# FFN attention scores: ScalarE copies one half of each group to SBUF, and VectorE takes its maxima there

**Profile.** How to read it: one execution, slowest core, us unless ns; L and a number is a source line. 1 busy time by engine, 2 the same in 40 slices (tenths; PEclk the granted TensorE clock), 3 DMA queues, 4 the chain that set the end, 5 groups by cost and what they waited for, 6 DMA issues and landing times.

```text
span 699.0 us, 21022 instructions; the slowest of 8 cores (690.4 to 699.0 us)
## 1 busy us (share of the span) xinstructions
PE 613.5 (88%) x9230; PEld 361.3 (52%) x9230; DVE 422.6 (60%) x776; ACT 309.9 (44%) x577; POOL 95.9 (14%) x214
## 2 busy tenths in 40 slices
...
## 3 DMA queue, kind: packets, MB, share of 16 engines
...
## 4 chain that ended last, share of the span: by engine, by line
PE 72%; DVE 16%; ACT 5%; issue 4%; POOL 2%; POOLq 0%; ACTq 0%; DVEq 0%
PE banks L1143 36%; PE banks L1149 33%; DVE row_max L1093 8%; ACT probs L887 4%; PE banks L1345 2%; PE banks L1288 1%; DVE context_t L1117 1%; DVE v_full L1078 1%; DVE context_t L1115 1%; POOL node_t L762 1%; DVE v_full L1075 1%; DVE probs L1114 0%; DVE v_full L1082 0%; POOL node_t L765 0%; ACT context_t L910 0%
## 5 line engine op out<-in xcount | busy, mean ns | idle before, releaser
L1093 DVE TENSOR_REDUCE row_max<-banks 128x4 f32<-128x1024 f32 (+1 forms) x144 | 160.9, 1170 | 90.0 <-PE banks L1143 89.8
L887 ACT ACTIVATE probs<-banks 128x1024 f32<-128x1024 f32 (+1 forms) x160 | 145.1, 936 | 92.5 <-PE banks L1143 91.2
L1143 PE MATMUL banks<-q_heads,k_heads 32*128 32x256 f32 (+1 forms) x1152 | 90.7, 426 | 16.3 <-ACT probs L887 10.5
L1143 PE MATMUL banks<-k_heads,q_heads 32*128 32x256 f32 (+1 forms) x1152 | 80.7, 406 | 13.0 <-ACT k_heads L838 7.1
L1143 PEld LDWEIGHTS banks<-q_heads,k_heads 32*128 32x128 f32 (+1 forms) x1152 | 54.5, 192 | 47.3 <-ACT probs L887 24.7
L1143 PEld LDWEIGHTS banks<-k_heads,q_heads 32*128 32x128 f32 x1152 | 55.6, 195 | 37.5 <-issue 16.5
L754 POOL TENSOR_TENSOR neg_max<-row_max,zeros 128x8 fp32r<-128x8 f32 (+1 forms) x72 | 16.4, 228 | 413.7 <-DVE row_max L1093 413.6
L1126 DVE TENSOR_TENSOR n_tok<-probs 128x512 f32<-128x512 f32 x48 | 33.2, 692 | 55.8 <-PE banks L1143 28.9
L1143 PE MATMUL banks<-probs,v_full 128*32 128x256 f32 x768 | 53.2, 397 | 0.4 <-issue 0.4
L1143 PE MATMUL banks<-max_rows,pick_max 8*128 8x512 f32 (+1 forms) x320 | 49.7, 596 | 0.0
L1149 PE MATMUL banks<-edge_t,w_n 128*32 128x256 f32 x768 | 48.2, 386 | 1.3 <-DVE row_max L1093 1.1
...
## 6 DMA issues: line engine op xcount, KB each, us to landing
...
```

The lines of the kernel that those rows point to most:

```text
L887: done(act.activation(probs_of(b, j, g, p)[0:rows, :, 0:kt, :] .rearrange("p c k t -> p c (k t)"), psum[0:rows, b0:b0 + 2, 0:kt * T], ACT. ...
L1093: done(dve.reduce_max(maxima, scores, AX_X, negate=True), "max_taken", a)
L1143: return nc.tensor.matmul(bank_ap, lhs, rhs, start=start, stop=stop, **kw)
```

**Timings so far.**

| | us |
|---|---|
| median of two runs | 698.61 (697.28 to 699.95) |
| the profiled execution, its own time | 700.76 |
| span of its slowest core | 699.0 |
| spans of its eight cores | 690.4 to 699.0 |
| busy: TensorE | 613.5 (88%) |
| busy: VectorE | 422.6 (60%) |
| busy: ScalarE | 309.9 (44%) |
| busy: GpSimd | 95.9 (14%) |

**Task.**

```python
def _mha(q, k, v, wq, wk, wv, wo):          # d = 256, H = 8, dh = 32, S = 256
    qh = (q @ wq).reshape(B, S, H, dh)
    kh = (k @ wk).reshape(B, S, H, dh)
    vh = (v @ wv).reshape(B, S, H, dh)
    scores = jnp.einsum('bqhd,bkhd->bhqk', qh, kh) / jnp.sqrt(jnp.asarray(dh, q.dtype))
    attn = jax.nn.softmax(scores, axis=-1)
    ctx = jnp.einsum('bhqk,bkhd->bqhd', attn, vh).reshape(B, S, d)
    return ctx @ wo
nodes = {-1: inputs}
for c in range(NUM_NOD):                     # six nodes
    ...
    q = ew[c, 0] * (nodes[in_q] @ We[eq] + be[eq])
    k = ew[c, 1] * (nodes[in_k] @ We[ek] + be[ek])
    v = ew[c, 2] * (nodes[in_v] @ We[ev] + be[ev])
    o = _mha(q, k, v, Wq[c], Wk[c], Wv[c], Wo[c])
    nodes[c] = act_w[c] * o + q
```

**Modification.** A new step CP in each FFN group lets ScalarE copy the second half of the group's scores (two banks, 128x1024) into a new SBUF buffer, `late_scores`, one for each of the two samples in flight. The second MX of the group reads that buffer in place of the banks, so the banks of this half wait for CP and no longer for MX. CP waits for the scores and for the last maximum that read the buffer. The whole ORDER, attention stages included, is another one, and so are the banks in it.

```diff
     if k in ("S", "ST"):
-        return [("MX" if k == "S" else "EX", b, j, key[3], p) for p in range(2)]
+        return [("MX" if k == "S" else "EX", b, j, key[3], 0), ("CP" if k == "S" and j >= FFN0 else "MX" if k == "S" else "EX", b, j, key[3]) + ((1,) if k == "ST" or j < FFN0 else ())]
...
+def last_copied(b, j, g):
+
+    if g:
+        return b, j, g - 1
+    old = (b - SLOTS, LAST) if j == FFN0 else stage_before(b, j)
+    return (*old, last_group(old[1])) if old[0] >= 0 else None
...
-MR1.1 ST1.1.0@4 QH0.2.1 QH0.2.0 S0.2.0@0 EX1.1.0.1 EX1.1.0.0 S0.2.1@4 MX0.2.0.1 MX0.2.1.0 FU16@2 MX0.2.1.1 PV1.1.0@3
...
+S1.2.1@4 CP1.2.0 MX1.2.0.0 Q0.3@2 MX1.2.0.1 V0.3@0 MX1.2.1.0 CP1.2.1 NM1.2.0 MX1.2.1.1 QB0.3 VE0.3 V1.2@1 NM1.2.1
...
+        late_scores = [sb(f"late_scores{s}", [P, 2, 2 * T]) for s in range(SLOTS)]
...
+            elif k == "CP":
+
+                g = a[3]
+                act.wait_ge(sem["scores_ready"], reached(a, "scores_ready", ("S", b, j, g)))
+                if last_copied(b, j, g):
+
+                    act.wait_ge(sem["max_taken"], reached(a, "max_taken", ("MX",) + last_copied(b, j, g) + (1,)))
+                b0 = BANK["S", b, j, g][2]
+                done(act.activation(late_scores[s][:, :, :], psum[:, b0:b0 + 2, :], ACT.Copy), "scores_copied", a)
...
                 g, p = a[3:]
-                dve.wait_ge(sem["scores_ready"], reached(a, "scores_ready", ("S", b, j, g)))
+                if p and j >= FFN0:
+                    dve.wait_ge(sem["scores_copied"], reached(a, "scores_copied", ("CP", b, j, g)))
+                else:
+                    dve.wait_ge(sem["scores_ready"], reached(a, "scores_ready", ("S", b, j, g)))
...
-                    scores = psum[:, b0:b0 + 2, :].rearrange("p c (q t) -> p (c q) t", q=QT)
+                    scores = (late_scores[s][:, :, :] if p and j >= FFN0 else psum[:, b0:b0 + 2, :]
+                              ).rearrange("p c (q t) -> p (c q) t", q=QT)
                 done(dve.reduce_max(maxima, scores, AX_X, negate=True), "max_taken", a)
...
-                events += [(name, reader) for reader in bank_readers(old, i)]
+                events += [("scores_copied" if reader[0] == "CP" else name, reader) for reader in bank_readers(old, i)]
```

More of the change, by code:

```diff
@@ L240 @@
[L240 to L269, removed]
@@ L275 @@
-EX1.6.0.1 PA1.6.0.0 PS0.7.1 LNN2.0 ST1.6.1@0 RC0.7.1 PA1.6.0.1 PV1.6.0@7 EX1.6.1.0 NR0.7.1 PS1.6.0 EX1.6.1.1 OB0.7.1
-PA1.6.1.0 RC1.6.0 PV1.6.1@5 PA1.6.1.1 NR1.6.0 PS1.6.1 TR2.0@4 RC1.6.1 FA0 OB1.6.0@7 NR1.6.1 TRE2.0 Q2.0@6 LNS0.7
-OB1.6.1 QB2.0 LNP0.7 NE1.6.0 NE1.6.1 Q1.7@5 QI2.0 LNN0.7 QB1.7 FG0 V1.7@6 QH1.7.1 QH1.7.0 QC2.0 FX0 S1.7.1@0 VE1.7
-STORE0 S1.7.0@4 MX1.7.1.0 MX1.7.0.1 OA1.7@0 MX1.7.1.1 XB2.0 V2.0@1 MX1.7.0.0 NM1.7.1 LOADX3 QS2.0 K2.0@2 NM1.7.0 VE2.0
-QH2.0.1 MT1.7@1 MR1.7 KI2.0 ST1.7.0@4 LNS3.0 KC2.0 EX1.7.0.0 LNP3.0 KS2.0 EX1.7.0.1 PA1.7.0.1 ST1.7.1@4 KH2.0
@@ L280 @@
-PA1.7.0.0 PV1.7.0@2 EX1.7.1.0 PS1.7.0 EX1.7.1.1 PA1.7.1.0 RC1.7.0 PV1.7.1@1 PA1.7.1.1 PS1.7.1 NR1.7.0 S2.0.2@4 RC1.7.1
-LNN3.0 TR3.0@2 MX2.0.2.0 OB1.7.0 TRE3.0 MX2.0.2.1 Q3.0@2 NR1.7.1 S2.0.1@4 NM2.0.2 QB3.0 MX2.0.1.1 OB1.7.1 QI3.0
-MX2.0.1.0 K3.0@1 QC3.0 FA1 NM2.0.1 QS3.0 S2.0.3@4 K2.1@0 MX2.0.3.0 KI3.0 V3.0@2 KI2.1 KC3.0 MX2.0.3.1 QH3.0.1 KS3.0
-NM2.0.3 S2.0.0@4 VE3.0 MX2.0.0.1 KH3.0 MX2.0.0.0 S3.0.3@0 MX3.0.3.0 NM2.0.0 S3.0.1@4 MX3.0.3.1 MT2.0@0 K3.1@1 MR2.0
-MX3.0.1.0 KI3.1 NM3.0.3 S3.0.0@0 MX3.0.1.1 MX3.0.0.0 NM3.0.1 ST2.0.0@4 MX3.0.0.1 EX2.0.0.0 LNS1.7 NM3.0.0 S3.0.2@0
@@ L285 @@
-EX2.0.0.1 ST2.0.1@4 LNP1.7 MX3.0.2.1 MX3.0.2.0 PV2.0.0@2 EX2.0.1.0 LNN1.7 NM3.0.2 EX2.0.1.1 MT3.0@0 FG1 ST2.0.2@4
-MR3.0 PV2.0.1 EX2.0.2.0 FX1 SM2.0.0 EX2.0.2.1 SW2.0.0 STORE1 ST3.0.0@4 RC2.0.0 NR2.0.0 PV2.0.2@0 EX3.0.0.1 OB2.0.0@1
-EX3.0.0.0 XB3.0 ST2.0.3@4 V2.1@2 EX2.0.3.0 PV3.0.0@3 EX2.0.3.1 KH2.1 ST3.0.1@4 PV2.0.3 EX3.0.1.1 SM2.0.1 EX3.0.1.0
-SW2.0.1 VE2.1 ST3.0.2@4 RC2.0.1 NR2.0.1 PV3.0.1 EX3.0.2.0 OB2.0.1 SM3.0.0 EX3.0.2.1 SW3.0.0 ST3.0.3@4 XA2.0 RC3.0.0
-LNS2.1 PV3.0.2@1 EX3.0.3.0 NR3.0.0 V3.1@0 LNP2.1 EX3.0.3.1 LNN2.1 PV3.0.3 KH3.1 XB2.1 TR2.1@3 SM3.0.1 TRE2.1 OB3.0.0@2
@@ L290 @@
-SW3.0.1 VE3.1 Q2.1@3 RC3.0.1 QB2.1 NR3.0.1 QH2.1.1 OB3.0.1 QH2.1.0 S2.1.2@4 XA3.0 LNS3.1 S2.1.0@0 MX2.1.0.1 LNP3.1
-LNN3.1 MX2.1.2.1 TR3.1@2 XB3.1 MX2.1.2.0 TRE3.1 Q3.1@3 MX2.1.0.0 NM2.1.2 NM2.1.0 QB3.1 MT2.1@0 QH3.1.1 QH3.1.0
-S3.1.2@4 MR2.1 ST2.1.0@0 MX3.1.2.0 MX3.1.2.1 EX2.1.0.1 EX2.1.0.0 NM3.1.2 S3.1.0@4 ST2.1.1@0 MX3.1.0.1 EX2.1.1.0
-MX3.1.0.0 PV2.1.0@6 EX2.1.1.1 NM3.1.0 MT3.1@4 PV2.1.1 MR3.1 ST3.1.0@0 SM2.1.0 SW2.1.0 EX3.1.0.1 EX3.1.0.0 RC2.1.0
-ST3.1.1@0 PV3.1.0@4 NR2.1.0 EX3.1.1.0 EX3.1.1.1 PV3.1.1 ST3.1.2@0 SM3.1.0 SW3.1.0 OB2.1.0@6 EX3.1.2.0 EX3.1.2.1
@@ L295 @@
-RC3.1.0 ST3.1.3@0 PV3.1.2@5 NR3.1.0 EX3.1.3.0 EX3.1.3.1 PV3.1.3 OB3.1.0@4 SM3.1.1 SW3.1.1 ST2.1.2@0 RC3.1.1 EX2.1.2.0
-NR3.1.1 EX2.1.2.1 OB3.1.1 PV2.1.2@5 XA3.1 ST2.1.3@0 LNS3.2 EX2.1.3.1 EX2.1.3.0 LNP3.2 PV2.1.3 LNN3.2 SM2.1.1 SW2.1.1
-TR3.2@4 TRE3.2 RC2.1.1 OA3.2@7 NR2.1.1 OB2.1.1 UE3.2.1 UE3.2.0 K3.2@5 XA2.1 LNS2.2 V3.2@6 KH3.2 LNP2.2 LNN2.2 Q3.2@5
-VE3.2 TR2.2@7 QB3.2 TRE2.2 OA2.2@6 QH3.2.0 QH3.2.1 S3.2.0@0 UE2.2.0 UE2.2.1 Q2.2@5 MX3.2.0.1 K2.2@6 MX3.2.0.0 QB2.2
-NM3.2.0 KH2.2 S3.2.1@0 QH2.2.1 QH2.2.0 S2.2.1@4 MX3.2.1.1 MX3.2.1.0 K2.3@2 MX2.2.1.1 NM3.2.1 MT3.2@0 KH2.3 V2.2@1
@@ L300 @@
-MX2.2.1.0 MR3.2 NM2.2.1 ST3.2.0@4 VE2.2 S2.2.0@0 EX3.2.0.0 EX3.2.0.1 MX2.2.0.0 K3.3@4 MX2.2.0.1 PV3.2.0@6 KH3.3
-PA3.2.0.1 NM2.2.0 ST3.2.1@0 PA3.2.0.0 PS3.2.0 EX3.2.1.0 MT2.2@4 K2.4@7 EX3.2.1.1 PA3.2.1.0 MR2.2 PA3.2.1.1 RC3.2.0
-ST2.2.0@0 NR3.2.0 PV3.2.1@4 EX2.2.0.1 OB3.2.0@6 EX2.2.0.0 PA2.2.0.1 PS3.2.1 PA2.2.0.0 PV2.2.0@5 RC3.2.1 ST2.2.1@0
-NR3.2.1 PS2.2.0 EX2.2.1.0 OB3.2.1 KH2.4 PA2.2.1.0 K3.4@4 NE3.2.1 RC2.2.0 NE3.2.0 EX2.2.1.1 NR2.2.0 OA3.3@6 KH3.4
-PA2.2.1.1 PV2.2.1@4 UE3.3.0 UE3.3.1 Q3.3@5 PS2.2.1 QB3.3 RC2.2.1 OB2.2.0@6 NR2.2.1 QH3.3.0 QH3.3.1 S3.3.0@0 OB2.2.1
@@ L305 @@
-MX3.3.0.0 V3.3@4 NE2.2.0 NE2.2.1 MX3.3.0.1 OA2.3@6 VE3.3 NM3.3.0 S3.3.1@0 UE2.3.0 UE2.3.1 Q2.3@4 MX3.3.1.0 QB2.3
-MX3.3.1.1 V2.3@6 QH2.3.0 NM3.3.1 QH2.3.1 S2.3.1@0 VE2.3 S2.3.0@4 MX2.3.1.0 MX2.3.0.1 MT3.3@0 MR3.3 K3.5@1 MX2.3.0.0
-MX2.3.1.1 ST3.3.0@4 NM2.3.0 NM2.3.1 K2.5@2 EX3.3.0.0 EX3.3.0.1 PA3.3.0.0 MT2.3@3 ST3.3.1@4 PA3.3.0.1 MR2.3 PV3.3.0@3
-KH3.5 V3.4@0 EX3.3.1.0 EX3.3.1.1 PS3.3.0 ST2.3.0@4 RC3.3.0 PA3.3.1.0 PA3.3.1.1 PV3.3.1@1 EX2.3.0.1 NR3.3.0 PS3.3.1
-EX2.3.0.0 PA2.3.0.1 VE3.4 OB3.3.0@3 PA2.3.0.0 ST2.3.1@4 RC3.3.1 NR3.3.1 PV2.3.0@0 EX2.3.1.0 OB3.3.1 EX2.3.1.1 PS2.3.0
@@ L310 @@
-KH2.5 NE3.3.0 PV2.3.1@1 PA2.3.1.1 RC2.3.0 PA2.3.1.0 NR2.3.0 V2.4@2 PS2.3.1 NE3.3.1 VE2.4 OB2.3.0@0 RC2.3.1 OA3.4@2
-NR2.3.1 OB2.3.1 UE3.4.0 UE3.4.1 Q3.4@1 NE2.3.1 NE2.3.0 QB3.4 OA2.4@0 QH3.4.1 QH3.4.0 S3.4.0@4 UE2.4.0 UE2.4.1 Q2.4@1
-MX3.4.0.1 QB2.4 MX3.4.0.0 QH2.4.0 NM3.4.0 S2.4.0@4 QH2.4.1 S2.4.1@0 MX2.4.0.1 MX2.4.1.0 K2.6@6 MX2.4.1.1 MX2.4.0.0
-NM2.4.1 S3.4.1@0 NM2.4.0 K3.6@4 MX3.4.1.1 MX3.4.1.0 MT2.4@5 MR2.4 NM3.4.1 ST2.4.0@0 MT3.4@5 EX2.4.0.0 EX2.4.0.1
-PA2.4.0.0 MR3.4 ST2.4.1@0 PA2.4.0.1 PV2.4.0@5 EX2.4.1.0 PS2.4.0 EX2.4.1.1 PA2.4.1.0 RC2.4.0 ST3.4.0@0 PA2.4.1.1 KH2.6
@@ L315 @@
-NR2.4.0 PV2.4.1@7 EX3.4.0.0 OB2.4.0@6 EX3.4.0.1 PA3.4.0.0 PS2.4.1 ST3.4.1@0 PA3.4.0.1 RC2.4.1 NR2.4.1 PV3.4.0@5
-EX3.4.1.0 PS3.4.0 EX3.4.1.1 OB2.4.1 PA3.4.1.0 RC3.4.0 PV3.4.1@7 PA3.4.1.1 KH3.6 NE2.4.0 PS3.4.1 NE2.4.1 NR3.4.0
-OA2.5@4 RC3.4.1 NR3.4.1 OB3.4.0@5 UE2.5.0 UE2.5.1 Q2.5@7 OB3.4.1 QB2.5 NE3.4.0 NE3.4.1 OA3.5@4 QH2.5.0 QH2.5.1
-S2.5.1@0 UE3.5.0 UE3.5.1 S2.5.0@4 MX2.5.1.1 MX2.5.1.0 Q3.5@2 QB3.5 MX2.5.0.1 NM2.5.1 V3.5@0 QH3.5.1 MX2.5.0.0 QH3.5.0
-NM2.5.0 S3.5.0@4 VE3.5 S3.5.1@0 MX3.5.0.0 MX3.5.1.1 MT2.5@4 MR2.5 K3.7@5 MX3.5.1.0 MX3.5.0.1 ST2.5.0@0 NM3.5.1 NM3.5.0
@@ L320 @@
-V2.5@6 EX2.5.0.1 EX2.5.0.0 PA2.5.0.1 MT3.5@7 MR3.5 ST2.5.1@0 PA2.5.0.0 VE2.5 PV2.5.0@6 EX2.5.1.0 PS2.5.0 EX2.5.1.1
-K2.7@7 PA2.5.1.0 RC2.5.0 PA2.5.1.1 NR2.5.0 ST3.5.0@0 KH2.7 PV2.5.1@7 EX3.5.0.0 OB2.5.0@6 EX3.5.0.1 PA3.5.0.0 PS2.5.1
-PA3.5.0.1 PV3.5.0@4 RC2.5.1 ST3.5.1@0 NR2.5.1 PS3.5.0 EX3.5.1.0 OB2.5.1 KH3.7 PA3.5.1.0 V3.6@7 NE2.5.1 EX3.5.1.1
-NE2.5.0 RC3.5.0 PA3.5.1.1 PV3.5.1@6 NR3.5.0 PS3.5.1 VE3.6 OA2.6@5 RC3.5.1 NR3.5.1 OB3.5.0@4 UE2.6.0 UE2.6.1 Q2.6@6
-OB3.5.1 QB2.6 NE3.5.1 NE3.5.0 OA3.6@5 QH2.6.1 QH2.6.0 S2.6.1@0 UE3.6.1 UE3.6.0 S2.6.0@4 MX2.6.1.0 MX2.6.1.1 Q3.6@0
@@ L325 @@
-QB3.6 MX2.6.0.0 NM2.6.1 V2.6@2 QH3.6.1 MX2.6.0.1 QH3.6.0 NM2.6.0 S3.6.1@4 VE2.6 S3.6.0@0 MX3.6.1.1 MX3.6.1.0 MT2.6@6
-MR2.6 MX3.6.0.1 NM3.6.1 ST2.6.0@4 MX3.6.0.0 EX2.6.0.0 NM3.6.0 EX2.6.0.1 ST2.6.1@0 PA2.6.0.0 PA2.6.0.1 PV2.6.0@6
-EX2.6.1.0 MT3.6@7 MR3.6 PS2.6.0 V2.7@4 EX2.6.1.1 PA2.6.1.0 RC2.6.0 PA2.6.1.1 ST3.6.0@0 NR2.6.0 PV2.6.1@7 EX3.6.0.1
-OB2.6.0@6 EX3.6.0.0 PA3.6.0.1 PS2.6.1 RC2.6.1 PA3.6.0.0 ST3.6.1@0 VE2.7 NR2.6.1 PV3.6.0@5 EX3.6.1.0 PS3.6.0 EX3.6.1.1
-OB2.6.1 PA3.6.1.0 RC3.6.0 PV3.6.1@7 PA3.6.1.1 NE2.6.0 PS3.6.1 NR3.6.0 Q2.7@4 RC3.6.1 NE2.6.1 OB3.6.0@5 NR3.6.1 QB2.7
@@ L335 @@
-PA3.7.1.1 NR3.7.0 PS3.7.1 RC3.7.1 FA2 OB3.7.0 LNS2.7 NR3.7.1 LNP2.7 LNN2.7 OB3.7.1 FG2 FA3 LNS3.7 LNP3.7 FX2 STORE2
-LNN3.7 FG3 FX3 STORE3
```

(24 more changed lines are left out.)

108 lines of the change are left out of this document (98 added, 10 removed).

**Predicted.** The prediction took TensorE as nearly the bound in the FFN: 5 us from waits for maxima, 2 us from the first stretch and new order, less 1 us for exponentials, so 698.6 - 6 = 692.6 us; expected 692.5, between 681 and 705 us.

**Effect.** Change in run time: -2.4%.

The kernel with the change takes 683.20 us (median of 9 runs, 681.54 to 684.69); the kernel before, with runs on the same chip added, has a median of 700.21 us. The ratio is 0.976, with a 95% interval of 0.973 to 0.978: faster by 2.4%, about 17 us. One of the eight runs of the kernel before was slow, at 745.30 us; the ratio is of the fast runs alone. The profiled execution took 683.21 us.

What follows compares the result with a forecast made beforehand.

Steps and rivals of the forecast that it cites:

- TensorE as the bound, its idle time in the FFN as the ceiling of a better order: In the six FFN nodes TensorE is nearly the bound; its 28.7 us of idle time is all a better order can win.
- Bank time, free about 1.0 us after the scores and not 2.4: The second pair of score banks is free after the copy, about 1.0 us, not after two maxima, about 2.4 us.
- The waits for maxima, about 7 us less: TensorE's FFN waits: 5 us of 7.6 us in samples 2 and 3; 2 us from samples 0 and 1 and the new order.
- On TensorE's path only the waits for maxima can shrink: Of TensorE's waits only those for maxima shrink: 7.6 us in samples 2 and 3, less in samples 0 and 1.
- 1 us for exponentials: Cost taken off the gain for exponentials on ScalarE that queue behind copies: 1 us.
- The clock, left out of the sum as "several us either way": The granted clock, 0.99 in one stretch and 0.94 in the other, can move the time by several us either way.
- Attention stages untouched by the copies: Copies don't touch the two attention stretches; the new order there can move the time by several us either way.
- Exponentials held up by copies, the way to a slower kernel: The kernel ends slower if copies on ScalarE delay exponentials, for which TensorE already waits 7.1 us in samples 2 and 3.
- the slower case: TensorE's wait for exponentials doubles in both stretches and the order wins nothing: about 707 us.
- the doubled wait for exponentials: TensorE's wait for exponentials, 7.1 us in samples 2 and 3, doubling in both stretches because copies delay them.

**Why the prediction was right in its direction and too small by more than half.**

Forecast were 692.5 us, 6 us less than before; measured were 683.2 against 700.2, 17 us less.

**Main cause.** The early release of the score banks, in an order built to use it. With the new order and the copies the kernel takes 683.2 us; with the same order and copies but the banks held until the second maximum it takes 708.7, and without the copies 708.3. The release is worth 25 us there. In the old order, with each copy placed behind the steps that were ready before it, copies and release together bring nothing (706.4 us against 701.6 for the kernel before, run beside it). The new order without the release is 10 us slower than the old one. Neither part alone makes the kernel faster; both together do. Of the 17.6 us between the spans of the slowest cores, 12.2 are idle time of TensorE and 5.4 its busy time.

The mechanism shows in one wait. At the same place of the two lists, the scores of the next group start 0.21 us after TensorE falls idle when the banks come free with the copy and the first maximum, and 1.35 us after when they come free with the second maximum. Over the FFN, TensorE is idle 13.3 us in the kernel after, 37.7 us in the same order without copies, and 23.9 us in the kernel before. Counted in the lists, the next writer of an FFN score bank half is another group's scores in 52 of 96 cases in the new order and 33 in the old: the new order brings the scores close together, which pays when banks turn over quickly and costs when they don't. That this is what makes the new order sensitive is read from lists and traces, not tested by itself. The Trainium skill, "Perfetto Trace Analysis", section "Identifying Performance Opportunities", says that the same gap coming back on the engine that should be saturated can mean that SBUF or PSUM has no room for the next tile. The trace with the banks held agrees: 28.1 us of TensorE's waits in the FFN end with a maximum.

**TensorE as the bound, its idle time in the FFN as the ceiling of a better order: right.** The ceiling was put at 28.7 us in two rough stretches, one of which took in some 30 us of attention stages; the FFN itself has 23.9 us of idle time, and 10.6 of it went.

**Bank time, free about 1.0 us after the scores and not 2.4: half right.** The copies end 1.1 us after their scores (median). But the next scores need all four banks, so they wait for the first maximum too: all four are free 1.9 us after the scores on average, and 3.2 us in the kernel before.

**The waits for maxima, about 7 us less: sized well, with luck.** In the FFN they fell from 9.3 us (3.2 + 6.1) to 3.1 (1.7 + 1.4), by 6.2. But the 6.2 is the difference of two larger terms that the sum doesn't have: in the new order without the copies these waits are 27.9 us.

**"On TensorE's path only the waits for maxima can shrink": the first step that failed.** The sum had 6 us of idle time less; over the whole span it fell by 12.2 us, from 85.5 to 73.3. Of that, 10.6 us lie in the FFN, and 4.4 of these were other waits, for exponentials (7.8 to 5.4 us) and turned maxima (3.4 to 1.7) among them, where the sum had added 1 us for exponentials. The prediction read the release's worth off the waits of the old order, and they don't price it: it was worth 25 us in the new order, and in the old one no idle time went (23.9 to 23.6 us in the FFN). That the old order had been laid out to avoid such waits is a reading, and not tested.

**The clock, left out of the sum as "several us either way": the second, and the smaller term.** TensorE's busy time fell by 5.4 us for the same matmuls, from 613.5 to 608.1. On the slowest cores it fell by 10.7 us in the FFN, at a granted clock of 0.99 and 1.00 after 0.98 and 0.96, and rose by 5.3 us outside it. It depends on the core: on average over the eight, the FFN's busy time went from 418.8 to 411.2 us, and its idle time from 24.3 to 13.2. The new order without copies has the lower busy time in the FFN too (411.5 us on its slowest core), so this belongs to the order and not to the release.

**Attention stages untouched by the copies: right, and the sum had nothing for them.** On the slowest cores all that lies outside the FFN took 3.7 us more, 253.8 to 257.5 us. That was busy time for the same matmuls, 5.3 us more, which in the kernel after differs from core to core (187.6 to 197.5 us); idle time fell by 1.5 us. On average over the eight cores this part went from 251.9 to 253.4 us. On the slowest cores, with waits for maxima, other idle time and busy time in the FFN, and the rest: -6.2 - 4.4 - 10.7 + 3.7 = -17.6 us, the difference of the spans, 699.0 and 681.4.

**Exponentials held up by copies, the way to a slower kernel: not in the changed kernel,** where waits for them fell. But copies can hold up ScalarE: with each copy directly behind its scores in the old order, ScalarE waited 82.6 us for scores at its copies and the kernel took 748.3 us, where the slower case was forecast at 707 us. The way was another than the doubled wait for exponentials: TensorE's wait for those was 21.6 us, after 15.2 in the kernel before, and it waited 24.8 us for values and edges of ScalarE, for which it shows no wait before.
